# Two expert layers that both fetch float32 weights, in units of two slots

**Trace summary.** The page is one execution under the profiler, slowest core; times in us unless marked ns, Lnnn a source line. Parts: engine busy times, 40 slices in busy tenths (PEclk is TensorE's granted clock), DMA queues, the critical chain, the costliest instruction groups (busy, mean ns, idle before and its releaser), DMA issues. The chain is left out here.

```text
span 4588.3 us, 58653 instructions; the slowest of 8 cores (4411.5 to 4588.3 us)
## 1 busy us (share of the span) xinstructions
PE 3340.2 (73%) x17648; PEld 1663.8 (36%) x17648; DVE 1326.7 (29%) x3315; ACT 932.2 (20%) x1899; POOL 1641.9 (36%) x1637
## 2 busy tenths in 40 slices
PE   2525867677956868588847777754699999999990
PEld 2412323333422334233413333334344444444440
DVE  2401212111211212122245777433122222222223
ACT  1200111111101111111124666422111111111110
POOL 1254545545354455456321000012433333333332
PEclk9987988898978989789979999865799999999995
DMA  5287498891989856800074000242545423543208
GB/s 177 91 190 204 75 252 170 209 276 38 199 191 261 157 184 132 212 17 22 10 229 134 10 10 6 70 147 104 212 177 177 175 94 112 175 179 114 88 22 297
DMA packets 282905, 642.60 MB, mean 140 GB/s; under 512 B 161264, under 2 KB 161520, under 8 KB 260080
## 3 DMA queue, kind: packets, MB, share of 16 engines
q0 software_dynamic: 226448, 474.57, 40.3%
q1 hardware_dynamic: 56160, 164.28, 10.1%
HBM read 1586.65 MB, written 513.28 MB: 458 GB/s over the span
## 5 line engine op out<-in xcount | busy, mean ns | idle before, releaser
L636 PE MATMUL pGU<-ring,xT 128*128 128x512 bf16 x7480 | 1834.4, 390 | 281.1 <-DMA ring<-wexp,widx 196.9
L636 PEld LDWEIGHTS pGU<-ring,xT 128*128 128x128 bf16 x7480 | 742.5, 100 | 1207.0 <-issue 393.8
L657 PE MATMUL pO<-ring,hidT 128*128 128x512 bf16 x3740 | 992.9, 389 | 0.0
L357 POOL DMA_INDIRECT ring<-wexp,widx x759 | 752.0, 991 | 655.9 <-PE pO L657 333.0
L561 DVE COPY hidT<-pHT 128x256 bf16<-128x256 bf16 x935 | 272.9, 292 | 2377.0 <-PE pHT L645 1796.6
L408 ACT ACTIVATE sg<-pGU 128x256 f32<-128x256 f32 x935 | 357.6, 384 | 2710.3 <-PE pGU L636 2206.3
L357 POOL DMA_INDIRECT ring<-wbf,widx x429 | 424.2, 989 | 800.2 <-PE pO L657 790.1
L645 PE MATMUL pHT<-idb_sb,hid 128*128 128x128 bf16 x1870 | 261.8, 223 | 308.2 <-DVE hid L566 259.2
L566 DVE TENSOR_TENSOR hid<-sg,pGU 128x256 bf16<-128x256 f32 x935 | 393.1, 420 | 273.2 <-ACT sg L408 168.5
L657 PEld LDWEIGHTS pO<-ring,hidT 128*128 128x128 bf16 x3740 | 333.3, 100 | 233.9 <-issue 22.2
L645 PEld LDWEIGHTS pHT<-idb_sb,hid 128*128 128x128 bf16 x1870 | 181.4, 99 | 547.9 <-issue 343.1
(11 more groups left out here) (151 smaller groups left out, 2038.2 us busy)
## 6 DMA issues: line engine op xcount, KB each, us to landing
yexp<-ot SPq DMA_DIRECT2D x85, 512.0 KB
xg<-xsort SPq DMA_DIRECT2D x85, 256.0 KB
xres<-ring SPq DMA_DIRECT2D x32, 512.0 KB, 2.9
ring<-wexp,widx POOLq DMA_INDIRECT x759
xsort<-zero SPq DMA_DIRECT2D x46, 256.0 KB, 4.2
ring<-xin SPq DMA_DIRECT2D x16, 512.0 KB, 4.0
xb_a<-xres SPq DMA_DIRECT2D x16, 512.0 KB
x<-xb_a SPq DMA_DIRECT2D x16, 512.0 KB
```

The lines of the kernel that those rows point to most:

```text
L357: e.indirect_dma_start(ring0[:, lo:lo + CW], None, wrows, bass.IndirectOffsetOnAxis(widx[:, j:j + 1], axis=0), bounds_check=bound, oob_is_ ...
L636: ins = e.matmul(pGU[m % 2][:], xT[s % NX][:, k * 128:(k + 1) * 128], weights(g, k), start=(k == 0), stop=(k == DC - 1))
L657: ins = e.matmul(pO[s2 % 2][:, n * 512:(n + 1) * 512], hidT[i % 3][:, c * 128:(c + 1) * 128], weights(g2, GE // 512 + 2 * c + n), start=(g ...
```

**Starting point.**

| what | value |
|---|---|
| time, median of 3 runs | 4619.6 us (4583.86 to 4734.16) |
| time of the profiled execution | 4589.83 us |
| span of the slowest core | 4588.3 us |
| spans of dies 0 and 1 (median of their cores) | 4442.3 and 4576.6 us |
| PE busy, slowest core | 3340.2 us (73%) |
| POOL busy, slowest core | 1641.9 us (36%) |
| issues of fetches from `wexp`, of stores to `wbf`, of fetches from `wbf` | 759, 253, 429 |

**Computes.**

```python
normed = _rmsnorm(_layernorm(x), norm_weight)
topk_w, topk_idx = jax.lax.top_k(softmax(normed @ router.T), 2)   # 8 experts
for e in range(8):
    gate, up = split(normed @ gate_up_weight[e].T)                # 2 x 2816
    out_e = (silu(gate) * up) @ down_weight[e].T
    moe_out += combine[..., e, None] * out_e
...
x = x + 0.5 * ffn(layernorm(x))
x = x + attention(layernorm(x))
x = x + 0.5 * ffn(layernorm(x))
```

**Patch.** The first layer no longer stores rounded weights, and so has no wait for such a store. The second layer reads `wexp` instead of `wbf`, in three pieces, and has 23 units of two slots instead of 39 units of one: 46 slots instead of 39, 759 fetches instead of 429.

```diff
-            krows = wbf.ap().rearrange("e g p c -> (e g p) c")
...
-        ffn_sublayer(1, xin, wexp, 3, K_B1, 2, True)
+        ffn_sublayer(1, xin, wexp, 3, K_B1, 2, False)
         attn_sublayer()
-        ffn_sublayer(2, x2, wbf, 1, K_B2, 1, False)
+        ffn_sublayer(2, x2, wexp, 3, K_B1, 2, False)
         final_sublayer()
```

**Estimate beforehand.** The prediction took TensorE to bound the second layer, and waits for fetches behind stores to lengthen the first. First layer 380 us less, second about 280 more: about 100 off the profiled 4590, so 4490 us, range 4370 to 4610.

**Effect.** Faster: a run takes 6.7% less time than it did.

The kernel became faster: the ratio of its time to the time before is 0.9335, with a 95% interval of 0.9175 to 0.9495. Before, the fastest execution took 4583.86 us. The changed kernel took 4292.05 and 4299.39 us; the ratio leaves out its two other executions (4573.9 and 4737.06 us), in which the cores of one die ran at a lower granted clock, and the two slower of the four before. The profiled execution took 4299.39 us, with cores between 4250.5 and 4297.5 us.

The account below looks back on a forecast made before the run.

Parts of the forecast that it names:

- The direction and its reason: Whole kernel: without stores the first layer takes 380 us less, the second about 280 more; chance of faster by over 2%: 0.56.
- the base: Whole kernel: the summed gain of about 100 us was taken from the profiled 4590 us, giving 4490 us.
- the waits left over: First layer: near 40 us at the first expert, 30 us at later switches; the second layer inherits the 70 us.
- The estimate that a fetch of 98 us fits into the 117 us: Expert switches: 98 us of fetch just fits the some 117 us from first place's release to last place's need.
- The pace: TensorE in both layers: 2.79 us a step, so the first layer's 506 steps would take 1412 us.
- A step that was wrong without harm to the number: First layer: empty fetches can't be issued until stores land; eight stretches of up to 44.6 us, some 350 us.
- The second layer's price: Second layer: 77 more steps, 215 us, and 70 us of waits in place of about 27; about 280 us more.
- The way to be slower that I named: Both layers fetching float32: fetch about 140 us, layers about 1600 us each, kernel 4730 us; chance slower by over 2%: 0.14.

**Why the prediction was wrong.**

I forecast faster, 4490 us in a range of 4370 to 4610 us; the undisturbed time is 4292 to 4299 us. The direction and its reason, that taking the stores away gives the first layer more than the second layer costs, were right. Two steps failed: the base from which the gain was taken, and the waits that I thought would be left over.

Some words first. A unit is two slots that share one expert, 22 steps. "Spells" are stretches, up to 28.6 us long before the change, in which ScalarE and VectorE sat idle while GpSimd issued DMAs without a pause, though TensorE had delivered their input; before the change cores 4 to 7 (die 1) had them and cores 0 to 3 did not. "Clean" cores are cores without spells. The length of a layer is counted from its first to its last issue of a weight fetch.

**The main cause of the gain** is that the first layer lost its stores. It shrank from 1862 to 1436 us on core 2, and from 1977 to 1424 us on core 7, while the second layer grew by 236 and 198 us. On core 2 TensorE's waits for weights in the first layer fell from 439.1 to 29.1 us. With the stores alone put back the first layer was at 1846 to 1936 us again on the clean cores and at 1952 to 2046 us on the others. The stores cost in two ways, told apart by stores that move no bytes and by fetches in one piece instead of three (the right column ran on another chip):

| first layer, clean cores, us | 44 issues a unit | 22 issues a unit |
|---|---|---|
| with the stores' bytes | 1846 to 1936 | 1822 to 1862 |
| with empty stores | 1658 to 1690 | 1459 to 1495 |

The changed kernel, with 33 issues and no stores, took 1421 to 1449 us on its clean cores and 1434 and 1469 us on cores 0 and 1, which had short spells. Bytes: some 40 us of stores for each expert (17.3 MB at 430 GB/s) stand in GpSimd's DMA queue ahead of the next unit's empty fetches, and TensorE waits for those; this alone holds the layer at its full length. Issues: 11 more of 1.29 us each, behind landings that GpSimd must wait for, make it late for the next expert; this alone holds more than half of the 420 us. The change removes both at once, and that is why it gives more than removing either.

**The step that failed first: the base.** I took the difference that I had worked out on core 2, about 100 us, from the profiled 4590 us, which core 7 had set. Core 7's span was 145 us longer than core 2's (4588.3 against 4443.3 us), 115 us of that in the first layer: 1977 us instead of 1862 us, and in it only about 195 us of waits for weights, but 242 us in which TensorE waited for VectorE's product. That row stood on the page of the slowest core (the transposes of the hidden values, 259 us behind VectorE), and I did not read it. It was the spells during GpSimd's rows of issues. After the change core 7 has none, and its first layer, at 1424 us, is no longer than core 2's. That the spells do not need a store was shown by 11 empty spare fetches a unit in the kernel without stores: first layers of 1858 to 1950 us on cores 4 to 7, with 448 to 643 us of spells for ScalarE. Whether the issues make them, or the packets that an empty DMA still sends, was not separated.

**The second: the waits left over.** I put 70 us of waits on each layer, 1480 us each. They were 29 and 35 us on core 2, none above 4.3 us, and the layers took 1436 and 1433 us: 91 us less than forecast in the two, 76 of them waits. The estimate that a fetch of 98 us fits into the 117 us before the last place is needed held nearly: at a switch to a new expert after the change TensorE loses some 10 us in 40 (core 2, 660 to 700 us). The pace held as well: without those waits the 506 steps of a layer took 2.78 and 2.76 us each, and I had used 2.79. The sum left out what lies outside the two layers, which grew by 37 us on core 2, 30 of them behind the last fetch. So core 2 gained 154 us instead of 100.

Base and gain are 145 and 54 us; less 8 us, by which core 3 now ends after core 2, they are the miss of 191 us.

**A step that was wrong without harm to the number.** I had it that the empty fetches can't be issued until the stores have landed. They were issued (from 628.85 us in one instance) and then stood behind the stores' bytes until 666 us. With that wait taken away, at the same bytes and order, core 0's first layer took 1857 us, as with it (1856 us). With the stores moved behind the next unit's fetches the same bytes let the clean cores run at 1565 to 1599 us.

**The second layer's price** was nearly right: 280 us forecast with its share of the waits, 236 us measured on core 2 (266 with the 30 us behind the last fetch) and 198 us on core 7; 35 us of the difference on core 2 are those waits. The way to be slower that I named, a fetch stretched to 140 us by neighbours, did not occur: on core 2 after the change a fetch still runs at 175 to 177 GB/s.

**My first explanation of the result** also fell in part. When 11 empty spare fetches a unit, without any store, had brought clean cores to 1652 and 1677 us, I held the issues for the larger cost; with half the issues and the stores' bytes the clean cores did not move (1822 to 1862 us). The two costs overlap, and neither has a fixed share: core for core, taking the bytes away gave 188 to 245 us with 44 issues, and some 365 us with 22.

**What to carry to other kernels.**

Read the rows of the core that sets the time, and subtract from that core; two dies that run the same program may lose their time in different places. A DMA that moves nothing still took its issue, 0.99 us and a gap of 0.30 us here, and still landed behind the bytes queued ahead of it (issued from 628.85 us, landed near 666 us): with one issuing engine, count its issues for each unit of work (here 44 at 1.29 us against 61 us of matmuls) as one counts its bytes. When two costs overlap, taking one away alone can show little (here nothing for half the issues while the bytes stayed), so an experiment on each alone must be followed by one on both.

**What was not expected of the hardware.**

- On some cores, and not on others, ScalarE and VectorE sat idle while GpSimd issued DMAs without a pause: spells up to 39 us, 773 us in all for ScalarE on one core with empty stores. In the kernel before and in most experiments they fell on cores 4 to 7, on another chip on cores 0 to 3; with spare fetches in a row cores 0 and 1 had them as well, and cores 2 and 3 did not. DMAs that moved no data did it too, stores or fetches.
- The changed kernel had few, and on the other die: none on cores 4 to 7, 164 us for ScalarE on core 1 (41 waits, none above 9.0 us), which has the longest first layer of the eight (1469 us). There GpSimd issues three and then waits 1.7 to 2.5 us for TensorE (556.63 to 577.05 us), so rows of three do not rule spells out.
- "SBUF — State Buffer" in the Trainium skill, section "Who interferes with whom", names one contention between engines, VectorE's port pair that GpSimd shares, and gives ScalarE ports of its own. The spells hit ScalarE as much as VectorE (643 and 615 us on core 7 with spare fetches in a row), so that rule doesn't account for them. What delays the two engines was not found; no run separated it further.
